# Moving three load halves from ScalarE to SP, and one small copy ahead of a layer norm, in a two-layer graph kernel

## The diff under test

SP issues both halves of the loads of the second pass's groups in buffers 0 to 2, where ScalarE issued one half. On GpSimd the copy that restores the last row block's last column of z is moved from behind the last row block that GpSimd norms to the front of that row block. VectorE's last layer norm works in a slot of `part` instead of in `v`.

```diff
+    sp_alone = [g for g in groups if g.second and place[g.n] < NBUF and not before[g.n].second]
     for g in groups[len(upper):]:
+        if g in sp_alone:
+            continue
         at = max(at + 5, free_at(g)) if taken_over(g) else max(at, free_at(g))
...
             for g in groups:
                 load_half(sp, g, 0)
+                if g in sp_alone:
+                    load_half(sp, g, 1)
...
+            v_last = part[:, (NB - 1) % 2].rearrange("p (t d) -> p t d", t=UT)
             dve.wait_ge(last_whole, 1)
             dve.wait_ge(act_done, NJ)
-            step(nc.vector.scalar_tensor_tensor(v[:, :, :], act_out[:, :, :], OUT_EPS,
+            step(nc.vector.scalar_tensor_tensor(v_last, act_out[:, :, :], OUT_EPS,
                                                 x_full[:, jobs[-1][1]], ALU.add, ALU.add))
...
             def row_block1(j):
                 r = jobs[j][1]
+                if j == NJ - 2:
+                    c = jobs[-1][1]
+                    pool.wait_ge(mul_done, max(unit.u for unit in units if unit.c == c) + 1)
+                    g.tensor_copy(x_full[:, c, :, D - 1], x1_last[:, c]).then_inc(last_whole, 1)
                 pool.wait_ge(act_done, j + 1)
                 add_relu1(g, step, r)
...
-            r = jobs[-1][1]
-            pool.wait_ge(mul_done, max(unit.u for unit in units if unit.c == r) + 1)
-            g.tensor_copy(x_full[:, r, :, D - 1], x1_last[:, r]).then_inc(last_whole, 1)
             pool.wait_ge(y_stored, stored[0])
```

More of the change, by code:

```diff
@@ L655, in _ @@
             for t in range(UT):
-                step(nc.vector.bn_stats(stats[:, t, :], v[:, t, :]))
+                step(nc.vector.bn_stats(stats[:, t, :], v_last[:, t, :]))
             steps_done()
@@ L660, in _ @@
             steps_done()
-            step(nc.vector.tensor_tensor(v[:, :, :], v[:, :, :], wide(moments[:, :, 0]), ALU.subtract))
+            step(nc.vector.tensor_tensor(v_last, v_last, wide(moments[:, :, 0]), ALU.subtract))
             root, half_var, rest = last_rstd[:, 0], last_rstd[:, 1], last_rstd[:, 2]
@@ L679, in _ @@
             steps_done()
-            nc.vector.tensor_tensor(last_out[:, :, :], v[:, :, :], wide(root), ALU.mult
+            nc.vector.tensor_tensor(last_out[:, :, :], v_last, wide(root), ALU.mult
                                     ).then_inc(last_y, 1)
```

## The program it belongs to

```python
# layer 1
agg = relu((adj @ x) @ W_agg)
s = sigmoid(w)[:, None]
z = layernorm(x + s * agg + (1 - s) * x)
# layer 2
adj_norm = adj / adj.sum(axis=1, keepdims=True)
y = layernorm(z + relu(adj_norm @ (z @ weight)) + 1e-4)
```

## Baseline

| | |
|---|---|
| median of 3 runs | 1656.33 us (1655.79 to 1658.52) |
| profiled execution, its own time | 1654.16 us |
| span of its trace | 1652.4 us |
| TensorE (PE) busy | 1605.0 us, 97% |
| VectorE (DVE) busy | 1373.2 us, 83% |
| ScalarE (ACT) busy | 416.5 us, 25% |
| GpSimd (POOL) busy | 642.4 us, 39% |
| mean granted clock | 0.993 |

### One profiled run, no edit

How to read it: one execution, slowest core, us unless ns; L and a number is a source line. 1 busy time by engine, 2 the same in 40 slices (tenths; PEclk the granted TensorE clock), 3 DMA queues, 4 the chain that set the end, 5 groups by cost and what they waited for, 6 DMA issues and landing times.

```text
span 1652.4 us, 18167 instructions
## 1 busy us (share of the span) xinstructions
PE 1605.0 (97%) x5558; PEld 1030.9 (62%) x5558; DVE 1373.2 (83%) x1223; ACT 416.5 (25%) x524; POOL 642.4 (39%) x952
## 2 busy tenths in 40 slices
PE   6899999999999999999999999999899999999996
PEld 2345556666766677777778787887454555555553
DVE  5687788978989878887999888889788898889885
ACT  0001122233232323333343434343111112212221
POOL 2032443152251414313241505039227546755575
PEclk9999999999999999999999999999999999999998
DMA  9999999999999859887787778668999999999980
GB/s 299 318 338 302 283 304 272 263 273 272 254 243 235 213 159 241 230 217 213 203 231 212 210 187 228 187 180 233 322 315 349 316 323 351 304 344 340 314 284 19
DMA packets 475952, 428.90 MB, mean 260 GB/s; under 512 B 54288, under 2 KB 472976, under 8 KB 475856
## 3 DMA queue, kind: packets, MB, share of 16 engines
q1 hardware_dynamic: 235296, 207.85, 45.5%
q10 hardware_dynamic: 235728, 208.05, 44.7%
q0 software_dynamic: 4832, 11.84, 2.1%
HBM read 419.40 MB, written 8.13 MB: 259 GB/s over the span
## 4 chain that ended last, share of the span: by engine, by line
PE 88%; ACTq 4%; DVE 4%; DMA 2%; POOL 1%; ACT 1%; issue 1%; POOLq 0%
PE sums L447 86%; ACTq L415 4%; PE fin L503 2%; DMA in_z_hi<-adj 1%; DVE a_lo L587 1%; DVE in_x_hi L582 1%; DVE a_full L582 1%; DMA a_full<-adj 1%; DVE in_z_hi L582 0%; ACTq L421 0%; ACT a_hi L520 0%; POOL sq L374 0%; DVE x_hi L587 0%; POOL y_out L782 0%; POOL v L393 0%
## 5 line engine op out<-in xcount | busy, mean ns | idle before, releaser
L582 DVE STREAM_TRANSPOSE a_full<-a_full 128x1024 f32<-128x1024 f32 (+1 forms) x520 | 616.2, 1210 | 48.5 <-DMA a_full<-adj 48.2
L447 PE MATMUL sums<-a_full,x_full 128*128 128x512 f32 x940 | 423.7, 598 | 17.2 <-DMA x_full<-x 13.3
L447 PEld LDWEIGHTS sums<-a_full,x_full 128*128 128x128 f32 x940 | 178.9, 192 | 213.9 <-issue 185.2
L587 DVE TENSOR_TENSOR a_lo<-a_full,a_hi 128x1024 fp32r<-128x1024 f32 x180 | 232.2, 1294 | 91.6 <-ACT a_hi L520 91.6
L520 ACT ACTIVATE a_hi<-a_full 128x1024 fp32r<-128x1024 f32 x180 | 185.5, 1054 | 432.6 <-PE sums L447 195.5
L741 POOL DMA_DIRECT2D partial<-part x15 | 9.9, 658 | 556.7 <-ACT part L534 556.7
L447 PE MATMUL sums<-a_lo,x_hi 128*128 128x512 f32 x504 | 201.9, 401 | 1.4 <-DVE a_lo L587 1.4
L447 PE MATMUL sums<-a_lo,z_hi 128*128 128x512 f32 x474 | 189.3, 399 | 1.1 <-DVE a_lo L587 1.1
L447 PE MATMUL sums<-a_hi,z_lo 128*128 128x512 f32 x434 | 189.3, 436 | 0.0
L447 PE MATMUL sums<-a_hi,z_hi 128*128 128x512 f32 x434 | 170.4, 393 | 0.0
L447 PE MATMUL sums<-a_hi,x_lo 128*128 128x512 f32 x362 | 159.8, 441 | 4.1 <-ACT a_hi L520 4.1
(11 more groups left out here) (113 smaller groups left out, 2074.2 us busy)
## 6 DMA issues: line engine op xcount, KB each, us to landing
a_full<-adj SPq DMA_DIRECT2D x1016, 128.0 KB, 5.6
a_full<-adj ACTq DMA_DIRECT2D x1016, 128.0 KB, 6.4
in_z_hi<-adj SPq DMA_DIRECT2D x192, 128.0 KB, 6.6
in_z_hi<-adj ACTq DMA_DIRECT2D x192, 128.0 KB, 7.6
in_z_lo<-adj SPq DMA_DIRECT2D x184, 128.0 KB, 6.8
in_z_lo<-adj ACTq DMA_DIRECT2D x184, 128.0 KB, 7.7
in_x_hi<-adj SPq DMA_DIRECT2D x144, 128.0 KB, 8.8
in_x_hi<-adj ACTq DMA_DIRECT2D x144, 128.0 KB, 9.2
```

Of the source, the lines that this page charges most:

```text
L447: return nc.tensor.matmul(dst, left, right, start=start, stop=False, skip_group_check=True)
L582: nc.vector.transpose(chunk, chunk).then_inc(turned, 1)
L587: nc.vector.tensor_tensor(pair_of(room(unit.group, low=True), unit), pair_of(room(unit.group), unit), high_of(pair).bitcast(F32), ALU.subtract
```

## Expected

It took TensorE's starving at the change of passes and VectorE's late last layer norm to set the end. From 1656.3 us it took 5 and 3 us, giving 1648.3; predicted 1648 us, range 1645 to 1652.

## Measured

The kernel now needs 0.58% more time.

The changed kernel takes 1665.83 us (median of 6 runs, 1663.32 to 1671.29) against 1656.8 us before (median of 6): ratio 1.0058, 95% interval 1.004 to 1.0077. It is slower by about 9 us, where 8 us less were forecast.

The account below looks back on a forecast made before the run.

Parts of the forecast that it names:

- 5 us at the change of passes: Change of passes: taking the load blocks off ScalarE was counted to regain 5 of the 5.5 us TensorE lost there.
- 3 us at the end: End of the kernel: with the copy ahead, VectorE's last layer norm starts 3.3 us earlier, counted as 3 us.
- ScalarE's load blocks starved TensorE, and taking them away closes the gap: Change of passes: load blocks of 5.36 and 5.95 us delay ScalarE's high parts; TensorE loses 5.5 us from 1160 to 1175.
- SP can issue the 48 transfers by about 1187, and three groups in place cover it: Second pass's loads: SP issues 48 instead of 24, some 33 us from 1153.6; groups four to six come in time.
- The last norm starts 3.3 us earlier: End of the kernel: VectorE's last layer norm starts at about 1638.7 instead of 1642.02, no longer behind GpSimd's late copy.
- The strongest way to the other side: Early second pass: SP's loads 7 us or more late, TensorE loses some 10 us; about 1658 us, slower given 0.04.

## Afterwards

### Why the prediction was wrong

The forecast was 1648 us, by 5 us at the change of passes and 3 us at the end. The measured time is 1665.83 us.

- **ScalarE's load blocks starved TensorE, and taking them away closes the gap: right.** TensorE's loss from 1160 to 1175 fell from 5.5 to 0.65 us, VectorE kept up, and the granted clock there was 1.00 instead of 0.93. Between two dense layers ahead of and behind the change of passes the changed kernel took 6.9 us less.

- **SP can issue the 48 transfers by about 1187, and three groups in place cover it: this step failed, and it is the main cause.** It counted what SP needs to issue, at ScalarE's 0.7 us each, and took the rate of the transfers for granted. SP issued until 1195.9, the bytes arrived until 1210.5, and TensorE stood still for 10.9 us and then ran for a while at the lower clock level (granted clock 0.54 from 1215 to 1220): 13.8 us lost between the next two dense layers, against the 6.9 gained. The reason is where the transfers write. Before, SP filled partitions 0 to 63 and ScalarE 64 to 127, at 343 GB/s together where both were at work; with SP alone, the three groups came one half after the other, at about 209 GB/s, or at 201 together with ScalarE, which by then wrote the same upper half for groups that were due later. Over the 35 us from 1170 the rate was 236 GB/s instead of 308. With the upper halves given back to ScalarE, but behind its last high parts, the rate was 332 GB/s, the wait was gone and the kernel took 1651.9 us against 1655.0 before.

- **How the late bytes stopped TensorE.** The 10.9 us ended with a low part of the fifth group, whose high part had been started at 1197.2. VectorE made it only at 1213.0, since the turning of the late sixth group stands ahead of it in VectorE's program. No run moves this low part forward, so how much of the wait that alone would save is open.

- **It was not the pace of issuing.** With ScalarE's later loads held back until the sixth group had landed, SP issued the same 48 transfers in 31.7 us instead of 40.2, and the sixth group was turned 13 us earlier. The kernel still took 1666.9 us, as ScalarE then had 32 loads to issue before a high part, and TensorE waited 15.9 us for it. Nor is it enough to let SP alternate between the halves: the rate reached only 254 GB/s and the time was 1661.9 us. The upper half still took 69% of the bytes, and even where ScalarE was all but silent and SP wrote both halves evenly, SP moved 252 of the 255 GB/s counted there; why a single queue stays there is open.

- **The last norm starts 3.3 us earlier: right; that this shortens the kernel by 3 us: wrong.** With the early copy and VectorE's new slot alone, and the loads shared as before, the kernel took 1653.9 against 1655.2 us, ratio 0.9999 (0.9989 to 1.0008). The forecast took VectorE's last norm for what sets the end and did not ask what ends the program. That is GpSimd: the end came 12.8 to 12.9 us after the first of its last four stores in both kernels, although VectorE's norm started 3.3 us earlier in the changed one. With GpSimd's last norm left out as well the kernel took 1649.75 against 1655.01 us, ratio 0.9971, and ended 2.9 us after VectorE's stores were issued.

- **The strongest way to the other side** was named rightly in kind (loads of SP late, VectorE waiting for them in order, TensorE losing some 10 us early in the second pass). It was given 1658 us, and slower as a whole a chance of 0.04, with delays in issuing as its mechanism instead of the rate by half.

What stays open is why the changed kernel's times spread so much more than those before (1663.3 to 1671.3 against 1655.8 to 1658.5). Of the 9.1 us between the two spans, 6.9 were lost around the change of passes; another 2.1 lie in the first pass, ahead of what was changed.

### What to carry to other kernels

When two queues write different partitions, the split is part of the bandwidth: before moving one queue's share to the other, ask which partitions are written at each moment, and count bytes by the time they are due, not instructions issued. Here the block of issues that held up ScalarE could be put later on ScalarE itself, behind its last high parts, instead of on another engine; held until other loads had landed, it stood ahead of the next high part, and the kernel took 1666.9 us. And before shortening the engine that finishes last in the chain, compare the distance from each engine's last work to the end of the span in two traces; the one with the same distance in both is the first suspect for what sets the end, and making it early is the test.

### What the hardware showed that was not expected

- Transfers into one half of the partitions moved 201 to 213 GB/s in all, whether one queue or two issued them, and into both halves 343, while the DMA engines looked equally busy (1.11 in a stretch at 343 GB/s, 1.14 in one at 201): their busy share does not show this loss, the GB/s beside it does. One queue that alternated between the halves in transfers of 128 KB, nearly alone, moved 255.
- GpSimd's DRAIN at the end took 8.73 us behind its last stores in all eight traces, whose last stores came at very different times. With GpSimd early, only 2.9 us lay between the issue of VectorE's last stores and the end.
